# A graph layer with sixteen edge steps moved ahead of the atom steps, and a table filled whole

## The diff under test

It has five parts. Steps are now a list of places (edge group, atom pair): sixteen places with edges alone, then one atom pair in each and an edge group in three of four. The whole table is filled with zeros (50 chunks, twelve at once and then three in each step), no `xi` is stored into it, and the second stage adds `xi` for all pairs. The targets of the first eight edge groups are loaded by a DMA of their own, so their gathers don't wait for the transposed indices. The edge loads have a ring of four buffers instead of two, the gathers run 28 groups ahead instead of 32, and the source rows are stored in 8 copies instead of 16. Some constants are set by VectorE instead of GpSimd.

```diff
-    AHEAD = 32
-    COPIES = 16
+    AHEAD = 28
+    COPIES = 8
+    RING = 4
-    DIRECT = 10
+    FIRST = 16
+    FILL_NOW = 12
+    FILL_STEP = 3
+    EARLY = 8
-    CCHUNKS = -(-(DUMP + EG - DIRECT * PAIR) // (128 * CROWS))
-    ACC_ROWS = DIRECT * PAIR + 128 * CROWS * CCHUNKS
+    CCHUNKS = -(-(DUMP + EG) // (128 * CROWS))
+    ACC_ROWS = 128 * CROWS * CCHUNKS
...
+        places = [(g, -FIRST + g) for g in range(FIRST)]
+        g = FIRST
+        for a in range(PAIRS + 1):
+            with_edges = a % 4 != 3 and g < EGROUPS + 2
+            places.append((g if with_edges else -9, a))
+            g += with_edges
         def edges(step):
-            for g in range(EGROUPS + 2):
-                step(g, g < EGROUPS, 1 <= g <= EGROUPS, g >= 2)
+            for g, a in places:
+                step(g, a, 0 <= g < EGROUPS, 1 <= g <= EGROUPS, 2 <= g < EGROUPS + 2)
...
+            sp.dma_start(dst_i[:, 0:EARLY, :], dst[0:EARLY * EG]
+                         .rearrange("(g p j) -> p g j", p=128, j=ET)).then_inc(s_dst, 16)
...
-            pool.wait_ge(s_cdve, 2)
+            pool.wait_ge(s_dst, 16)
...
             def scatter(c):
                 if c == 0:
                     pool.wait_ge(s_filled, 16 * CCHUNKS)
-                    for k in range(4):
-                        pool.wait_ge(s_sp[k], 16 * DIRECT // 2)
...
             for q in range(2):
                 add_bias(0, q)
+            for q in range(2):
+                add_sums(0, q)
...
+            act.wait_ge(s_dst, 16)
+            for c in range(FILL_NOW):
+                fill_table(c)
...
-                    if UNITS * g + u < CCHUNKS:
-                        fill_table(UNITS * g + u)
+                    if u < FILL_STEP and g >= 0 and FILL_NOW + FILL_STEP * g + u < CCHUNKS:
+                        fill_table(FILL_NOW + FILL_STEP * g + u)
...
-            def sums(i, q, h, direct):
+            def sums(i, q, h):
                 n = PER * i + q
-                if direct:
-                    pe.wait_ge(s_xj[q], 16 * (i + 1))
-                else:
-                    pe.wait_ge(s_add, 2 * (i - DIRECT) + q + 1)
+                pe.wait_ge(s_add, 2 * i + q + 1)
```

More of the change, by code:

```diff
@@ L124, in gnn_kernel @@
         irow = sb("irow", [64, 2, EG], i32)
-        irow_f = sb("irow_f", [64, 2, ET, 128])
-        dst_i = sb("dst_i", [128, ET, 64], i32)
+        irow_f = sb("irow_f", [128, 2 * EG])
+        rows_f = irow_f[0:EGROUPS, :].rearrange("g (c j p) -> g c j p", c=2, j=ET)
+        dst_i = sb("dst_i", [128, 64, ET], i32)
         src_f = sb("src_f", [128, ET, 64])
@@ L132, in gnn_kernel @@
         xe_own = sb("xe_own", [128, 8, ET * F])
-        attr = sb("attr", [128, 2, ET * K])
-        srow = sb("srow", [128, 2, EG])
+        attr = sb("attr", [128, RING, ET * K])
+        srow_own = sb("srow_own", [128, 2, EG])
+        srow = [srow_own[:, i, :] for i in range(2)] + [irow_f[:, i * EG:(i + 1) * EG] for i in range(2)]
         ee = sb("ee", [128, 2, EG])
@@ L180, in gnn_kernel @@
         s_idx = sem("indices_loaded")
+        s_dst = sem("first_targets_loaded")
         s_pad = sem("padding_set")
         s_const = sem("constants_made")
+        s_dconst = sem("constants_by_vector")
+        s_wk = sem("edge_weight_zeros")
         s_iT = sem("indices_transposed")
@@ L198, in gnn_kernel @@
         s_ga = [sem(f"gathered_{i}") for i in range(GATHERED)]
-        s_la = [sem("edge_loads_even"), sem("edge_loads_odd")]
+        s_la = [sem(f"edge_loads_{i}") for i in range(RING)]
         s_pass = sem("pool_passed")
@@ L265, in bank, with atoms @@
             return 4 * q + 2 * (s % 2)
+        places = [(g, -FIRST + g) for g in range(FIRST)]
[4 more added lines that the diff above has]
+            g += with_edges
+        assert g == EGROUPS + 2
         def edges(step):
-            for g in range(EGROUPS + 2):
-                step(g, g < EGROUPS, 1 <= g <= EGROUPS, g >= 2)
+            for g, a in places:
+                step(g, a, 0 <= g < EGROUPS, 1 <= g <= EGROUPS, 2 <= g < EGROUPS + 2)
+        def atoms(a):
+            return 0 <= a < PAIRS, a == PAIRS
         LINKS = 2 * NRES + 1
@@ L286, in load_attr @@
                 n = 128 if g < EGROUPS - 1 else TAILP
-                sp.dma_start(attr[0:n, g % 2, :], edge_attr[g * EG:g * EG + n * ET, :]
-                             .rearrange("(p j) c -> p (j c)", j=ET)).then_inc(s_la[g % 2], 16)
+                sp.dma_start(attr[0:n, g % RING, :], edge_attr[g * EG:g * EG + n * ET, :]
+                             .rearrange("(p j) c -> p (j c)", j=ET)).then_inc(s_la[g % RING], 16)
             def load_srow(g):
-                sp.dma_start(srow[:, g % 2, :], src_rows[g, :, :].unsqueeze(1)
-                             .to_broadcast((COPIES, 128 // COPIES, EG))).then_inc(s_la[g % 2], 16)
+                sp.dma_start(srow[g % RING], src_rows[g, :, :].unsqueeze(1)
+                             .to_broadcast((COPIES, 128 // COPIES, EG))).then_inc(s_la[g % RING], 16)
             def first_x(g, q):
@@ L301, in load_x @@
                              .rearrange("(p j) f -> p j f", j=TILES)).then_inc(s_x[q], 16)
[L303 to L313, removed]
             def load_xj(base, q):
@@ L320, in load_xi @@
             def load_xi(i, q):
-                sp.dma_start(xi_nat[:, q, :, :], xi_dram[bass.ds((i - DIRECT) * PAIR + q * GROUP, GROUP), :]
+                sp.dma_start(xi_nat[:, q, :, :], xi_dram[bass.ds(i * PAIR + q * GROUP, GROUP), :]
                              .rearrange("(p j) f -> p j f", j=TILES)).then_inc(s_xi[q], 16)
@@ L326, in store_xi @@
                 sp.wait_ge(s_PU, UNITS * i + 2 * q + 2)
-                rows_of = acc if i < DIRECT else xi_dram
-                lo = (i if i < DIRECT else i - DIRECT) * PAIR + q * GROUP
-                sp.dma_start(rows_of[lo:lo + GROUP, :].rearrange("(p j) f -> p j f", j=TILES),
+                lo = i * PAIR + q * GROUP
+                sp.dma_start(xi_dram[lo:lo + GROUP, :].rearrange("(p j) f -> p j f", j=TILES),
                              z[:, 2 * (i % 2) + q, :, :]).then_inc(s_sp[2 * (i % 2) + q], 16)
             def next_x(g, q):
-                sp.wait_ge(s_X, UNITS * (g - 2) + 2 * q + 2)
+                if g >= 2:
+                    sp.wait_ge(s_X, UNITS * (g - 2) + 2 * q + 2)
                 first_x(g, q)
             def next_edges(g):
-                sp.wait_ge(s_aT, g - 1)
+                sp.wait_ge(s_aT, g - RING + 1)
                 load_attr(g)
-                sp.wait_ge(s_same, g - 1)
+                sp.wait_ge(s_same, g - RING + 1)
                 load_srow(g)
+            sp.wait_ge(s_pad, 1)
+            for c, dram in enumerate((src, dst)):
+                sp.dma_start(irow[0:EGROUPS - 1, c, :], dram[0:full].rearrange("(g e) -> g e", e=EG)).then_inc(s_idx, 16)
+                sp.dma_start(irow[EGROUPS - 1:EGROUPS, c, 0:TAIL],
+                             dram[full:E].rearrange("(o e) -> o e", o=1)).then_inc(s_idx, 16)
+            sp.dma_start(dst_i[:, 0:EARLY, :], dst[0:EARLY * EG]
+                         .rearrange("(g p j) -> p g j", p=128, j=ET)).then_inc(s_dst, 16)
+            for g in range(RING):
+                load_attr(g)
             sp.wait_ge(s_cdve, 1)
-            sp.dma_start(src_rows, irow_f[0:EGROUPS, 1, :, :].rearrange("g j p -> g (j p)").unsqueeze(1)
+            sp.dma_start(src_rows, irow_f[0:EGROUPS, 0:EG].unsqueeze(1)
                          .to_broadcast((EGROUPS, COPIES, EG))).then_inc(s_scr, 16)
@@ L349, in _ @@
             load_srow(1)
-            for g in range(1, EGROUPS):
-                for q in range(2):
[L353 to L359, removed]
+            sp.wait_ge(s_iT, 1)
+            load_srow(2)
+            load_srow(3)
+            for g, a in places[2:]:
+                if a == -2:
+                    for q in range(2):
+                        next_x(0, q)
+                for q in range(2):
+                    if 0 <= a and a + 1 < PAIRS:
+                        next_x(a + 1, q)
+                    if q == 0 and a >= 2:
+                        store_xi(a - 2, 1)
+                if 1 <= a:
+                    store_xi(a - 1, 0)
+                if 0 <= g and g + 2 < EGROUPS:
+                    next_edges(g + 2)
                 if g == ROWS_AT - 4:
@@ L364, in _ @@
                                      b.unsqueeze(0).to_broadcast((128, NRES, F))).then_inc(s_layer, 16)
[L365 to L368, removed]
+            store_xi(PAIRS - 1, 1)
             sp.wait_ge(s_X, UNITS * (PAIRS - 1))
@@ L376, in _ @@
             sp.wait_ge(s_sc, EGROUPS * ET * 16)
-            load_xj(0, 0)
-            load_xj(0, 1)
+            for q in range(2):
+                load_xj(0, q)
+                load_xi(0, q)
             def store(i, base, q):
@@ L383, in store, with pair @@
                              z[:, q, :, :]).then_inc(s_out[q], 16)
-            def pair(i, base, base_next, base_before, direct):
+            def pair(i, base, base_next, base_before):
```

(131 more changed lines are left out.)

24 lines of the change are left out of this document (7 added, 17 removed).

## What the kernel has to compute

```python
xa = ssp(x)
g = rbf @ W_k2f
xi = ssp(xa @ W_i + b_i)
xj_feat = ssp(xa @ W_j + b_j)
pxj = g * xj_feat[idx_j]                 # one row for each edge
xj = segment_sum(pxj, idx_i, n_atoms)    # idx_i = src, idx_j = dst
m = xi + xj
for l in range(3):
    y = ssp(m)
    m = m + (ssp(y @ W_res1[l] + b_res1[l]) @ W_res2[l] + b_res2[l])
m = ssp(m)
h = u * x + (m @ W_out + b_out)
return layernorm(x + h)
```

## Where the time went without the edit

| what | value |
|---|---|
| time, median of three | 2272.26 us |
| profiled execution, its own time / its span | 2274.76 us / 2272.7 us |
| busy: TensorE, ScalarE, VectorE, GpSimd | 90%, 87%, 75%, 75% |
| first and last row add start (L472) | 223.5 us, 758.6 us |
| first gather starts (L455), then one every | 11.98 us, 1.25 us |
| first transpose of the second stage (L1150) | 765.31 us |
| DMA moved in all | 388.91 MB |

### One profiled run, no edit

The page is one execution under the profiler, slowest core; times in us unless marked ns, Lnnn a source line. Parts: engine busy times, 40 slices in busy tenths (PEclk is TensorE's granted clock), DMA queues, the critical chain, the costliest instruction groups (busy, mean ns, idle before and its releaser), DMA issues.

```text
span 2272.7 us, 39275 instructions
## 1 busy us (share of the span) xinstructions
PE 2036.8 (90%) x9631; PEld 1273.0 (56%) x9793; DVE 1714.7 (75%) x4309; ACT 1975.4 (87%) x3726; POOL 1712.7 (75%) x1863
## 2 busy tenths in 40 slices
PE   2776999999960599999999999999999999999996
PEld 2676998999950244444444444444444444444443
DVE  2565998999950288888888888888888888888885
ACT  2565998999940599999999999999999999999995
POOL 7762777777756466667888888888888888888886
PEclk8888999999985799999999999999999999999998
DMA  8999998999953223233333334333333333333331
GB/s 283 409 407 355 260 270 231 261 261 261 263 130 27 48 102 111 102 111 148 128 122 138 138 138 148 148 148 129 124 134 139 138 148 148 148 134 123 131 138 65
DMA packets 140328, 388.91 MB, mean 171 GB/s; under 512 B 18619, under 2 KB 52135, under 8 KB 135127
## 3 DMA queue, kind: packets, MB, share of 16 engines
q1 hardware_dynamic: 97079, 319.28, 38.7%
q0 software_dynamic: 34496, 25.72, 7.9%
q10 hardware_dynamic: 8672, 42.93, 4.7%
HBM read 228.70 MB, written 159.15 MB: 171 GB/s over the span
## 4 chain that ended last, share of the span: by engine, by line
ACT 29%; PE 25%; issue 11%; DVE 2%; POOL 1%; ACTq 0%; DMA 0%; POOLq 0%; DVEq 0%; SPq 0%
ACT e L674 20%; PE ps L1174 12%; ACT t L685 9%; PE ps L1183 8%; PE ps L1150 4%; DVE uf L924 2%; PE ps L1162 1%; POOL message_sums L472 0%; ACTq L672 0%; POOL z L526 0%; DMA message_sums<-comb,rows 0%; POOL rstd L515 0%; DMA xj_nat<-message_sums 0%; DVE z L944 0%; DVE stats L953 0%
## 5 line engine op out<-in xcount | busy, mean ns | idle before, releaser
L1174 PE MATMUL ps<-ug,w 128*128 128x512 f32 x2352 | 1162.8, 610 | 8.4 <-issue 1.2
L924 DVE SCALAR_TENSOR_TENSOR ug<-t,ps 128x512 f32<-128x512 f32 x1176 | 762.9, 683 | 297.0 <-ACT t L685 286.0
L674 ACT ACTIVATE e<-ps 128x512 f32<-128x512 f32 x1372 | 790.9, 635 | 120.5 <-PE ps L1150 111.1
L1174 PEld LDWEIGHTS ps<-ug,w 128*128 128x128 f32 x2352 | 403.5, 189 | 527.4 <-DVE ug L924 374.3
L685 ACT ACTIVATE t<-e 128x512 f32<-128x512 f32 x784 | 515.6, 665 | 3.1
L685 ACT ACTIVATE t<-e,expb 128x512 f32<-128x512 f32 x588 | 452.9, 770 | 1.6
L472 POOL DMA_INDIRECT message_sums<-comb,rows x196 | 313.5, 1600 | 139.9 <-issue 132.0
L526 POOL TENSOR_SCALAR z<-z,rstd,shift 128x128 f32<-128x128 f32 x784 | 340.1, 458 | 20.8 <-POOL shift L521 20.8
L505 POOL TENSOR_TENSOR xj_nat<-xj_nat,xi_nat 128x1024 f32<-128x1024 f32 x78 | 184.7, 2368 | 157.8 <-DMA xi_nat<-atom_layer_results 157.8
L489 POOL TENSOR_TENSOR x_ring<-x_ring,u 128x1024 f32<-128x1024 f32 x98 | 230.7, 2380 | 96.5 <-DMA x_ring<-in_x_dram 96.4
L496 POOL TENSOR_TENSOR x_ring<-x_ring,brow 128x1024 f32<-128x1024 f32 x98 | 231.5, 2397 | 0.0
(11 more groups left out here) (118 smaller groups left out, 2477.7 us busy)
## 6 DMA issues: line engine op xcount, KB each, us to landing
x_ring<-in_x_dram SPq DMA_DIRECT2D x196, 512.0 KB, 5.4
xj_nat<-message_sums SPq DMA_DIRECT2D x98, 512.0 KB, 3.6
out_dram<-z SPq DMA_DIRECT2D x98, 512.0 KB, 2.6
message_sums<-start_rows ACTq DMA_DIRECT2D x40, 1024.0 KB, 12.4
atom_layer_results<-z SPq DMA_DIRECT2D x78, 512.0 KB, 3.8
xi_nat<-atom_layer_results SPq DMA_DIRECT2D x78, 512.0 KB, 4.5
srow<-source_rows SPq DMA_DIRECT2D x49, 256.0 KB
message_sums<-z SPq DMA_DIRECT2D x20, 512.0 KB, 21.3
```

The source lines that it names most:

```text
L674: nc.scalar.activation(e[:, q, h * HALF:(h + 1) * HALF], ps[:, bank(s, q) + h, :], ACT.Exp, **kw).then_inc(s_exp, 1)
L924: nc.vector.scalar_tensor_tensor(out=target[:, q, half], in0=t[:, q, half], scalar=CAP, in1=ps[:, lo + h, :], op0=ALU.min, op1=ALU.max).th ...
L1174: nc.tensor.matmul(ps[:, lo + h, :], w, ug[:, q, h * HALF:(h + 1) * HALF], start=bool(s % 2) and h == 0, stop=True, skip_group_check=True) ...
```

## Forecast, written ahead of the run

GpSimd's serial row adds were taken to bound the first stage, so their start counts. 2272 us less 36 (earlier first add), plus 5 (extra gathers) and 7 (hand-over), gave 2248 us, range 2212 to 2268 us.

## On the chip

Change in run time: +0.45%.

| what | before | after |
|---|---|---|
| time, median (8 runs each) | 2274.0 us | 2284.66 us |
| ratio, 95% interval | | 1.0045 [1.0032, 1.0058] |
| span of the profiled execution | 2272.7 us | 2280.5 us |
| first and last row add start | 223.5, 758.6 us | 191.3, 756.6 us |
| from first to last | 535.1 us | 565.3 us |

The kernel got slower by 0.45%. In a second session on one chip the changed kernel took 2282.56 us beside 2273.58 us, 1.0034 [1.0021, 1.0048].

The account below looks back on a forecast made before the run.

Parts of the forecast that it names:

- The bound: First stage: GpSimd's serial row adds, 49 groups in about 537 us, 11 us each, hold it; the second stage starts behind them.
- The start of the adds: First stage: first row add near 187 us, 36 us earlier, after about 70 MB of transfers taking 170 us.
- two or three atom steps: Ahead of the first add: atom steps in between, counted with 170 us of transfers and 8 us of start.
- the small gathers don't decide: Ahead of the first add: 28 gather groups, 5 us each from 8 us, end near 150 us and don't set its start.
- the adds' 540 us: First stage: time for the adds, longer than the atom steps' 500 us, so the adds still end last.
- The extra gathers that were priced: Between the adds: eight more groups carry two gathers, at some 0.6 us each, 5 us back.
- The atom stage: After the first add: 35 atom steps at 11 us and 14 at perhaps 9 us, about 500 us in all.
- The hand-over: Between the stages: four GpSimd passes and a first sum, TensorE 12 us behind the last add instead of 5, 7 us back.
- the unchanged pace of the second stage: Second stage: pace stays, as TensorE is 99% busy with and without the sum.
- The way to slower that was named: First stage: fills starve gathers and edge loads, lone steps take 15 us, atoms end last; about 2285 us; slower 0.09.

## Looking back

### Why the prediction was wrong

The forecast was 2248 us, 24 us less than the 2272 us that it started from; the kernel took 2284.66 us beside 2274.0 us, slower by 0.45%.

Main cause: the serial row adds end last in the first stage both times, and their run grew from 535.1 us to 565.3 us just as its start moved from 223.5 us to 191.3 us. That the atoms' transfers beside them hold them is shown: with these transfers cut to one eighth, and every instruction and wait kept, the run took 509.2 us and the kernel 2253 us. Before, the atom steps were over at 655 us and the last eight groups of adds came every 9.8 us on quiet DMA engines; after, atom steps ran until 749 us and the last eight came every 10.7 us. That accounts for 7 us of the 30.

The other 23 us lie in the first 40 groups, 0.5 to 0.6 us each, and their cause is open. Beside the first 20 the total traffic was equal, 255 GB/s before and 253 GB/s after, so the total doesn't explain them, and both kernels have gathers between these adds. In the next 20, seven intervals have gathers in the changed kernel alone; a part of the 12.5 us there may be that. The order of steps is not shown to explain them either. With the old order (four lone steps, then an edge group in every step) and the table still filled whole, the first 20 groups took even longer, 12.23 us against 12.02 us in the changed kernel and 11.49 us before; the next 20 took 11.05 us, but beside 191 GB/s and not 238. With gathers 32 groups ahead instead of 28 the first 20 stayed at 12.00 us. What is left are other parts of the change, which no run took back alone: the source rows in 8 copies instead of 16, the ring of four edge buffers, and every `xi` stored to its own array with the whole table filled.

Point by point:

- The bound was read rightly. It said that GpSimd's adds, each group behind the one before, hold the first stage, and they do, before and after.
- The start of the adds was nearly right. It was worked out from 70 MB at 412 GB/s and two or three atom steps: 187 us. Measured were 191.3 us, and GpSimd waited for the table's last chunk, 37.7 us behind its last gather. The engines moved 411 to 413 GB/s from 20 to 120 us and 359 GB/s from 120 to 180 us. There is some luck in the hit: 170 us and 8 us make 178 us, and the 9 us that remain are less than one atom step of 11 us, not two or three. That the small gathers don't decide was right too.
- The step that failed is "the adds' 540 us": 11 us for each group, and 0.6 us more for the eight further groups with gathers, which put 5 us into the sum. The run grew by 30.2 us, to 565.3 us, 11.7 us for each group. The 11 us were a mean over 39 groups beside atom steps and nine beside none, and it was carried over to an order in which the atom steps last as long as the adds. It was also too low beside atom steps, where the groups took 12.0 and 11.7 us instead of 11.5 and 11.1 us. The extra gathers that were priced are a small matter: with all 84 gathers between the adds left out the run was 5.3 us shorter, or some 12 us by an estimate that leaves out one irregular group.
- The atom stage was placed too early. It was to begin ahead of the first add, take "about 500 us" and end well before the adds; it began at 194 us, took 555 us and ended at 749.1 us, 7 us before the last add. The sixteen lone steps took 10.8 us each on average from 23 to 185 us, about as long as steps with atoms, and the last edge steps waited for late gathers. With gathers 32 groups ahead instead of 28 it ended at 727.0 us.
- The hand-over was right: 12 us behind the last add were forecast instead of 5 us; 13.3 us were measured instead of 6.7 us. So was the unchanged pace of the second stage. A further 3.2 us arose behind the first transpose, which the sum didn't have.
- The way to slower that was named (starved gathers and lone steps of 15 us, so that atoms start near 260 us and end last) did not happen: atoms started at 194 us and the adds still ended last. Its time, 2285 us, fits by chance.

In numbers: 2248 us, with 4 us more for the later start, 25 us for the longer run of adds and 3 us behind the first transpose, makes 2280 us, the span that was measured.

The Trainium skill bears on this in DMA: Bandwidth & Descriptors, Latency and other measured facts: it has the access latency of HBM at 0.2 us on average and 2 us at high load, and says that lighter load makes the fixed cost of a DMA smaller. The runs here agree in direction, with 9.7 us for a group without atom traffic and 11.7 us beside it, where most groups also have two gathers; they don't show how much of a landing is latency. The same page of the Trainium skill, Issuing engines are not separate DMA queues, says that transfers issued from different engines run on the same 16 DMA engines and interleave. By that, the adds of GpSimd would feel the loads and stores of SyncE, and the run with these cut agrees, with 56 us.

### What to carry to other kernels

A serial chain of small DMAs has no fixed price: read its pace separately where the DMA engines are loaded and where they are quiet, and before moving work beside it, ask which of the two it will then see. An idle stretch of the compute engines at the end of a stage is not free room if the DMA chain that ends the stage runs faster because of it; here that was worth 7 us. And when a chain's start is moved up, look for the work that refills its end: gathers that are issued between its links come only at its pace, and here the atom steps ended 22 us later with gathers 28 groups ahead than with 32. A change in five parts also leaves the loss hard to place: here 23 us of it could not be given to one part.

### What the runs showed of the hardware

- Four indirect adds of 128 rows of 512 bytes each, waited for together, took 9.6 to 9.75 us on quiet DMA engines (27 to 35 GB/s in all). At 235 to 255 GB/s in all, most of them with two gathers of 1.0 us in the gap, they took 11.1 to 12.2 us on average, and 11.5 us at 246 GB/s without these gathers. The issue of one add took 1.57 us at the median both before and after.
- At an equal total traffic (252 and 251 GB/s from 300 to 500 us) the same adds went at different paces, 70 and 66 in 200 us, in the kernels before and after the change. Which part of the change does it was not found.
- Twelve 1 MB fills put in the queue at once and three more with each step, while 64 KB gathers and 256 KB loads ran, kept the DMA engines at 413 GB/s from 20 to 60 us, and the gathers were still issued every 1.25 us.
